# Decay sums of a state-space scan: one fp32 product instead of rounded high and low parts

## The edit

The step dt*A is no longer split. GpSimd makes one product of triangle and steps in plain fp32, and TensorE takes it in two plain fp32 products, one to a half, with the triangle as it was loaded; the rounded copy of the triangle goes, and so do the two roundings.

```diff
             def decay_sums(n):
                 for i in range(2):
-                    pe.matmul(psum[:, 1 + i, :], tri_gt_r[:], dAtri_hi[:, 4 * i:4 * i + 4, :], start=True, stop=False)
-                    last = pe.matmul(psum[:, 1 + i, :], tri_gt_r[:], dAtri_lo[:, 4 * i:4 * i + 4, :], start=False, stop=True)
+                    last = pe.matmul(psum[:, 1 + i, :], tri_gt, dAtri[:, 4 * i:4 * i + 4, :], start=True, stop=True)
                 last.then_inc(m_L, 1)
...
-            act.activation(tri_gt_r[:], tri_gt, ACT.Copy).then_inc(m_tri, 1)
...
-                ve.tensor_tensor(dtA[b][:], dt_[b][:], a_neg..., ALU.mult).then_inc(m_dt_step, 1)
-                ve.tensor_copy(dtA_hi[b][:], dtA[b][:]).then_inc(m_dt_step, 1)
-                ve.tensor_tensor(dtA_lo[b][:], dtA[b][:], dtA_hi[b][:].bitcast(F32), ALU.subtract).then_inc(m_dtA, 1)
+                ve.tensor_tensor(dtA[b][:], dt_[b][:], a_neg..., ALU.mult).then_inc(m_dtA, 1)
...
-                for dst, part in ((dAtri_hi, dtA_hi), (dAtri_lo, dtA_lo)):
-                    last = gp.tensor_tensor(dst[:], tri_le..., part[b][:, t, :].bitcast(F32)..., ALU.mult)
-                last.then_inc(m_dAtri, 1)
+                gp.tensor_tensor(dAtri[:], tri_le..., dtA[b][:, t, :]..., ALU.mult).then_inc(m_dAtri, 1)
```

More of the change, by code:

```diff
@@ L174, in program @@
             dtbias = msm[:, DTB:MSMALL]
-            tri_gt_r = mb("tri_gt_r", [P, P], F32R)
             ones64 = mb("ones64", [P, NS])
@@ L195, in program @@
             dtA = [mb(f"dtA{b}", [P, MT, MH]) for b in range(2)]
[L196 to L199, removed]
+            dAtri = mb("dAtri", [P, MH, P])
             ecum = [mb(f"ecum{b}", [P, 2, MH]) for b in range(2)]
@@ L260, in program @@
         m_expA = sem("m_expA")
-        m_tri = sem("m_tri")
         m_btok = sem("m_btok")
@@ L642, in mamba_tensor @@
             normed(1)
-            pe.wait_ge(m_tri, 1)
             for s in SLOTS[:-2]:
@@ L945, in softplus_in @@
                 ve.tensor_copy(Btok[b][:], bdt[:, :, 0:NS]).then_inc(m_btok, 1)
-                ve.wait_ge(m_dt_step, 8 * g + 1)
+                ve.wait_ge(m_dt_step, 6 * g + 1)
                 ve.tensor_scalar(dta[:], dtx[:], -1.0, None, ALU.mult).then_inc(m_dt_step, 1)
-                ve.wait_ge(m_dt_step, 8 * g + 2)
+                ve.wait_ge(m_dt_step, 6 * g + 2)
                 ve.tensor_tensor(dtu[:], dtx[:], dta[:], ALU.min).then_inc(m_dtu, 1)
@@ L954, in softplus_out @@
                 ve.tensor_scalar(dta[:], dte[:], -0.5, 1.0, ALU.mult, ALU.add).then_inc(m_dt_step, 1)
-                ve.wait_ge(m_dt_step, 8 * g + 3)
+                ve.wait_ge(m_dt_step, 6 * g + 3)
                 ve.tensor_tensor(dta[:], dta[:], dte[:], ALU.mult).then_inc(m_dt_step, 1)
-                ve.wait_ge(m_dt_step, 8 * g + 4)
+                ve.wait_ge(m_dt_step, 6 * g + 4)
                 ve.wait_ge(m_dtl, g + 1)
                 ve.tensor_tensor(dtl[:], dtl[:], dta[:], ALU.max).then_inc(m_dt_step, 1)
-                ve.wait_ge(m_dt_step, 8 * g + 5)
+                ve.wait_ge(m_dt_step, 6 * g + 5)
                 ve.scalar_tensor_tensor(dt_[b][:], dtx[:], 0.0, dtl[:], ALU.max, ALU.add).then_inc(m_dt_step, 1)
-                ve.wait_ge(m_dt_step, 8 * g + 6)
-                ve.tensor_tensor(dtA[b][:], dt_[b][:], a_neg.unsqueeze(1).broadcast_to([P, MT, MH]), ALU.mult).then_inc(m_dt_step, 1)
-                ve.wait_ge(m_dt_step, 8 * g + 7)
-                ve.tensor_copy(dtA_hi[b][:], dtA[b][:]).then_inc(m_dt_step, 1)
-                ve.wait_ge(m_dt_step, 8 * g + 8)
-                ve.tensor_tensor(dtA_lo[b][:], dtA[b][:], dtA_hi[b][:].bitcast(F32), ALU.subtract).then_inc(m_dtA, 1)
+                ve.wait_ge(m_dt_step, 6 * g + 6)
+                ve.tensor_tensor(dtA[b][:], dt_[b][:], a_neg.unsqueeze(1).broadcast_to([P, MT, MH]), ALU.mult).then_inc(m_dtA, 1)
             def weighted(n, b, t):
@@ L1173, in decay_steps @@
                     gp.wait_ge(m_L, n - NSTATE)
-                for dst, part in ((dAtri_hi, dtA_hi), (dAtri_lo, dtA_lo)):
-                    last = gp.tensor_tensor(dst[:], tri_le.unsqueeze(1).broadcast_to([P, MH, P]),
-                                            part[b][:, t, :].bitcast(F32).unsqueeze(2).broadcast_to([P, MH, P]), ALU.mult)
-                last.then_inc(m_dAtri, 1)
+                gp.tensor_tensor(dAtri[:], tri_le.unsqueeze(1).broadcast_to([P, MH, P]),
+                                 dtA[b][:, t, :].unsqueeze(2).broadcast_to([P, MH, P]), ALU.mult).then_inc(m_dAtri, 1)
             def scan(n):
```

## The program it belongs to

```python
dt = softplus(dt_raw + dt_bias)
A = -exp(A_log)
A_bar = exp(A[None, None, :] * dt)
Bu = Bh[:, :, :, None, :] * (dt[..., None, None] * xh[..., None])
def _binary_op(left, right):
    a_l, b_l = left
    a_r, b_r = right
    return (a_l * a_r, a_r * b_l + b_r)
_, states = associative_scan(_binary_op, (A_bar[..., None, None], Bu), axis=1)
y = einsum('bthpn,bthn->bthp', states, Ch)
```

## Baseline

| what | us |
|---|---|
| time, median of 3 runs (lowest to highest) | 378.31 (377.74 to 378.67) |
| the profiled execution's own time; its span | 378.13; 376.3 |
| busy in the span: TensorE, VectorE, ScalarE, GpSimd | 333.1, 281.3, 226.9, 169.9 |
| stretch 78 to 90 us: TensorE, VectorE, ScalarE, GpSimd busy | 12.00, 10.43, 8.58, 6.63 of 12 |
| stretch 90 to 104 us: the same | 13.04, 13.52, 8.00, 7.81 of 14 |
| a rounding of dt*A on VectorE (L965, L967), 4 of each | 0.175 and 0.174 each |

### Profiler output for the unedited kernel

The page is one execution under the profiler, slowest core; times in us unless marked ns, Lnnn a source line. Parts: engine busy times, 40 slices in busy tenths (PEclk is TensorE's granted clock), DMA queues, the critical chain, the costliest instruction groups (busy, mean ns, idle before and its releaser), DMA issues.

```text
span 376.3 us, 6648 instructions; the slowest of 8 cores (374.6 to 376.3 us)
## 1 busy us (share of the span) xinstructions
PE 333.1 (89%) x2372; PEld 272.7 (72%) x2372; DVE 281.3 (75%) x815; ACT 226.9 (60%) x505; POOL 169.9 (45%) x159
## 2 busy tenths in 40 slices
PE   7797878899899999999997898997999997989981
PEld 4485756678777867877875797985787786679871
DVE  3664877998976977889878467866797797646673
ACT  0584766778462257788875573255888886463330
POOL 1303544644563967297782030143747867002120
PEclk9987899999999999999998999998999999899995
DMA  7900005000600000000005300060000000000001
GB/s 158 354 11 0 1 19 206 0 3 0 237 0 3 1 2 0 2 2 1 2 24 177 132 14 2 6 229 2 0 3 3 1 2 23 1 2 14 2 13 57
DMA packets 4902, 16.02 MB, mean 43 GB/s; under 512 B 646, under 2 KB 2054, under 8 KB 4358
## 3 DMA queue, kind: packets, MB, share of 16 engines
q1 hardware_dynamic: 4870, 15.60, 12.3%
HBM read 14.29 MB, written 0.66 MB: 40 GB/s over the span
## 4 chain that ended last, share of the span: by engine, by line
PE 41%; DVE 31%; ACT 10%; issue 8%; POOL 7%; DMA 2%; POOLq 0%; SPq 0%; DVEq 0%; ACTq 0%
PE psum L399 7%; PE psum L401 6%; PE psum L400 6%; DVE Pm L1634 5%; DVE cacc L938 5%; PE psum L1447 4%; POOL rnk L1737 3%; PE psum L1416 2%; PE psum L583 2%; POOL rk L1741 2%; DMA stage<-w_in 2%; PE psum L1429 2%; DVE gg L1972 2%; ACT ggT_hi L1943 2%; PE psum L1423 2%
## 5 line engine op out<-in xcount | busy, mean ns | idle before, releaser
L1525 ACT ACTIVATE Pm<-Pm,nb,s8q 128x256 f32<-128x256 f32 x80 | 47.1, 591 | 13.8 <-DVE nb L1639 13.7
L399 PE MATMUL psum<-hnT_hi,w_hi 128*128 128x384 f32 (+3 forms) x88 | 28.4, 322 | 5.2 <-DVE hnT_lo L1854 5.2
L1943 ACT ACTIVATE ggT_hi<-gg 128x384 fp32r<-128x384 f32 (+3 forms) x24 | 11.3, 471 | 30.5 <-DVE gg L1972 30.5
L938 DVE SCALAR_TENSOR_TENSOR cacc<-convx,msm,cacc 128x256 f32<-128x256 f32 x36 | 26.2, 730 | 4.0 <-ACT cacc L685 3.1
L1634 DVE CUSTOM_DVE_ANT_0 Pm<-psum,mask_sets 128x256 f32<-128x256 f32 x80 | 29.1, 419 | 0.0
L399 PE MATMUL psum<-wqkv_hi,hT_hi 128*128 128x512 f32 x64 | 27.6, 432 | 1.0 <-DVE hT_lo L1318 0.9
L1725 POOL TENSOR_TENSOR t<-t 128x512 f32<-128x512 f32 x10 | 13.0, 1296 | 33.5 <-DVE t L1354 33.5
L400 PE MATMUL psum<-hnT_lo,w_hi 128*128 128x384 f32 (+3 forms) x88 | 27.2, 309 | 0.0
L401 PE MATMUL psum<-hnT_hi,w_lo 128*128 128x384 f32 (+3 forms) x88 | 27.1, 308 | 0.0
L401 PE MATMUL psum<-wqkv_hi,hT_lo 128*128 128x512 f32 x64 | 25.7, 401 | 0.0
L400 PE MATMUL psum<-wqkv_lo,hT_hi 128*128 128x512 f32 x64 | 25.7, 401 | 0.0
(11 more groups left out here) (252 smaller groups left out, 1134.1 us busy)
## 6 DMA issues: line engine op xcount, KB each, us to landing
stage<-wqkv SPq DMA_DIRECT2D x2, 1536.0 KB, 8.3
stage<-w SPq DMA_DIRECT2D x2, 1386.0 KB, 8.3
tab<-rot SPq DMA_DIRECT2D x2, 768.0 KB, 10.7
stage<-w SPq DMA_DIRECT2D x2, 768.0 KB, 9.8
stage<-w_in SPq DMA_DIRECT2D x2, 612.0 KB, 7.7
xin<-x_in SPq DMA_DIRECT2D x4, 256.0 KB, 9.0
stage<-wo SPq DMA_DIRECT2D x2, 512.0 KB, 9.2
stage<-w_out SPq DMA_DIRECT2D x1, 512.0 KB, 9.0
```

The costliest lines, as they stand in the source:

```text
L399: pe.matmul(dst, hi_w, hi_x, start=start, stop=False, skip_group_check=True)
L938: ve.scalar_tensor_tensor(acc, convx[:, c, k:k + MW], convw[:, k, c:c + 1], acc, ALU.mult, ALU.add).then_inc(m_conv, 1)
L1525: last = act.activation(Pm[:, at, :, :], Pm[:, at, :, :], ACT.Exp, bias=nb[:, head:head + 1], scale=s8q[:, head:head + 1], accum_out=rs[:, ...
L1943: act.activation(ggT_hi[0:w, c, 0:tokens(b)], gg[c % 2][0:w, 0:tokens(b)], ACT.Copy).then_inc(f_gghi, 1)
```

## A guess before measuring

In the decay slots TensorE and VectorE were taken to limit in turn, with TensorE paying: 4.3 us, less 0.5 for small things and 0.5 hidden in gaps, gives +3.3, so 381.6 us, 8 in 10 between 379.4 and 383.6.

## On the chip

Change in run time: -0.68%.

| | before | after |
|---|---|---|
| time, median of 8 runs (lowest to highest), us | 378.92 (377.74 to 379.86) | 376.33 (375.36 to 376.98) |
| ratio to before, 95% interval | 1 | 0.9932 (0.9913 to 0.9950) |
| spans of the 8 cores in the profiled run, mean, us | 375.14 | 373.00 |

A forecast was written before the change was run, and what follows sets the result against it.

The forecast's parts named there:

- The price of the fp32 products: TensorE, decay slots: two fp32 products take about 1.86 us against 0.93; 5.6 us in six slots, 4.3 of it counted.
- GpSimd's pass sets nothing: Decay slots: GpSimd loses one 1.90 us pass each, 11 us in all, but idled 1.51 us awaiting y, so no gain.
- The small things taken back: VectorE loses two 0.17 us roundings in each of four groups, ScalarE one copy at the start; 0.5 us taken back.
- The strongest way to the other side: Late slots: freed GpSimd brings state and gating products earlier, longer products hide in TensorE's gaps; about 376.5 us; over 0.3% faster 0.08.
- Slot by slot: Decay slots: first, third, fourth, sixth lengthen by nearly 0.93 us, fifth by 0.6, second loses little.

## Looking back

### Why the prediction was wrong

The main cause of the measured gain is that half of GpSimd's triangle passes went, and with them the time in which VectorE's instructions with all operands in SBUF stood still behind such a pass. With one pass taken out of the kernel before and nothing else made faster, it took 372.29 us, 2.0% less. The fp32 products on TensorE give most of that back: with one pass and the four rounded products the ratio is 0.9798, with one pass and the two fp32 products, which is the change, 0.9932.

- **The price of the fp32 products.** Forecast from two records of 0.46 us to a product: 0.93 us more in each of six slots, 5.6 us in all, 4.3 of them on the path. The direction held, the size was a misreading: the price was worked out from 2.78 us for twelve fp32 records of 256 columns, which include the tail of the last record; they started 0.216 us apart, which makes 0.43 at 512 columns. That is how far apart the new records start: from the first product to TensorE's next instruction 1.81 us against 1.03, 0.78 us more in a slot. Between the kernels with one pass, fp32 and rounded, the stretch from ScalarE's exponential of tile 2's total decay to VectorE's first masked scores, in which the cores of one kernel agree (of before, six of the eight), is 4.1 us longer (83.0 and 78.8). With two passes it is only 2.7 us longer (85.9 and 83.2), and the whole time then cannot be told from before (1.0003). That 4.3 stands so near to 4.1 is luck in part: the price was smaller (4.7 us for six slots), and less of it was hidden.
- **GpSimd's pass sets nothing.** This is the step that failed. It was argued from the 1.51 us that GpSimd idled ahead of its next multiply: its own outputs come in time, so its work is free. For the decay sums they do come in time (TensorE stood idle ahead of none of them); what a pass costs is VectorE's time. In the kernel before, a conv step of 0.48 us issued during a pass took 2.00 us and ended 0.28 us behind the pass; a softplus step of 0.17 us took 1.82 us (dtu, from 58.03 to 59.85, beside a pass that ended at 59.82). In the same stretch, from tile 2 to the first scores, one pass less is worth 4.4 us with rounded products (83.2 to 78.8) and 2.9 us with fp32 ones (85.9 to 83.0). The forecast's sum has no such term. It is as large as the price of the products, so the stretch hardly changed (83.2 to 83.0).
- **The small things taken back.** VectorE's two roundings and ScalarE's copy were put at 0.5 us. Putting the roundings back into the changed kernel left it at 376.15 us: nothing that can be measured. The copy was not tried alone.
- **The strongest way to the other side**, given as 376.5 us, hit the time by luck. It had the longer products hide in TensorE's gaps; in the changed kernel they cost 4.1 us of the 4.7 that six slots of 0.78 make. Its other half, that the gain comes from GpSimd having less to do and so reaching its state and gating products earlier, falls: with GpSimd's work unchanged and only its pass started later, and GpSimd still idle behind it, the time went from a ratio of 0.9932 to 1.0033.
- **Slot by slot** (medians of the cores, from the two traces): tile 2 to 3, 3 to 4 and 5 to 6 became shorter by 1.07, 1.30 and 0.44 us in spite of the longer product; 4 to 5, 6 to 7 and tile 7 to the first scores became longer by 0.84, 0.60 and 1.14. The forecast had five of the six slots longer by 0.6 to 0.93 and one about as before.
- **Left open.** Of the 2.14 us by which the mean span fell, 0.55 lie between tile 2 and the first scores, where the runs show the two large terms. The rest lies where cores of one kernel differ by more than that: 0.74 from tile 0 to tile 2, 0.58 ahead of tile 0, 0.26 behind the first scores (there cores with the same code spread by 3.3 us). No run says how much of it is the edit's.

### What to carry to other kernels

Before a GpSimd pass is called free because GpSimd idles after it, look at VectorE's rows beside it: a group whose mean is far above its median (here 730 against 485 ns), with its long records ending just behind GpSimd's, is waiting while it counts as busy, and no idle time shows it. Then either shorten the pass or move it beside VectorE work that reads PSUM; the same pass, placed on the conv steps instead of beside Lx, cost 1% here (with Lx, VectorE's decayed products, which read PSUM). And a price on one engine that is worked out from its own rows holds only while the others keep their pace: the same products cost 2.7 us beside two passes and 4.1 beside one.

### What was not expected of the hardware

- VectorE's wait behind GpSimd lasts to the end of the whole GpSimd instruction (conv steps end 0.28 us behind the pass, dtu 0.03 us), and works the other way too: a pass issued while a conv step ran took 2.08 us instead of 1.90. Lx, which has an operand in PSUM, does not take part: it took 1.22 us beside a pass and 1.23 us with GpSimd idle. The Trainium skill (SBUF — State Buffer, "Who interferes with whom") also counts one-input `tensor_scalar` among the ops that can contend; here dta of 128x16, one, took 0.73 us beside a pass (85.05 to 85.78, the pass ended at 85.76) and 0.17 us elsewhere.
- Two fp32 products of 128x512 hold TensorE for 1.81 us until its next product starts, in four records 0.43 us apart; four rounded ones hold it for 1.03 us, 0.23 us apart; both at a granted clock of 1.00.
